# The maximum of the text softmax as a bias of per-head exponentials

## The diff under test

GpSimd no longer subtracts the maxima from the scores. ScalarE takes the exponential of each head of a tile by itself, in place, with the head's value as bias and a scale of -1. For that the keys carry a factor of -0.25 (through the two selector columns that they are multiplied by anyway), the mask is subtracted instead of added, DVE takes the minimum, and the test for fully masked rows turns its sign.

```diff
@@ GpSimd
-            def centre_steps(s, lo, hi):
-                for i in range(lo, hi):
-                    pool.wait_ge(s_max, group(s, i))
-                    m = mx[:, i, :].unsqueeze(2).to_broadcast([128, R, T])
-                    g.tensor_tensor(ps[i][:], ps[i][:], m, ALU.subtract).then_inc(s_centred, 1)
...
-                centre_steps(s, 0, 4)
...
-                centre_steps(s, 4, TS)
@@ ScalarE
             def prob(s, i):
-                act.wait_ge(s_centred, group(s, i))
-                a.activation(ps[i][:], ps[i][:], ACT.Exp, scale=SCALE).then_inc(s_prob, 1)
+                act.wait_ge(s_max, group(s, i))
+                for r in range(R):
+                    m = a.activation(ps[i][:, r, :], ps[i][:, r, :], ACT.Exp, bias=mx[:, i, r:r + 1], scale=-1.0)
+                m.then_inc(s_prob, 1)
@@ VectorE, mask_and_max
-                                m, ALU.add).then_inc(s_masked, 1)
+                                m, ALU.subtract).then_inc(s_masked, 1)
                 dve.wait_ge(s_masked, group(s, i))
-                v.tensor_reduce(mx[:, i, :], ps[i][:], AX_X, ALU.max).then_inc(s_max, 1)
+                v.tensor_reduce(mx[:, i, :], ps[i][:], AX_X, ALU.min).then_inc(s_max, 1)
@@ VectorE, padded_keys
-                v.tensor_scalar(pad_sum[:], mx[:], 0.5 * MASKED, float(PADKEYS), ALU.is_lt, ALU.mult).then_inc(s_norm[0], 1)
+                v.tensor_scalar(pad_sum[:], mx[:], -0.5 * MASKED, float(PADKEYS), ALU.is_gt, ALU.mult).then_inc(s_norm[0], 1)
@@ VectorE, selectors
-            v.tensor_scalar(sel[:, 0:1], low_rows[:], 1.0, None, ALU.add)
-            v.tensor_scalar(sel[:, 1:2], low_rows[:], -1.0, None, ALU.mult).then_inc(s_sel, 1)
+            v.tensor_scalar(sel[:, 0:1], low_rows[:], -SCALE, -SCALE, ALU.mult, ALU.add)
+            v.tensor_scalar(sel[:, 1:2], low_rows[:], SCALE, None, ALU.mult).then_inc(s_sel, 1)
```

More of the change, by code:

```diff
@@ L254, in program @@
         s_v_ps, s_va = sem("s_v_psum"), sem("s_va")
-        s_score, s_masked, s_max, s_centred, s_prob, s_pT_ps, s_pT, s_pv = (sem(f"s_{n}") for n in (
-            "score", "masked", "max", "centred", "prob", "pT_psum", "pT", "pv"))
+        s_score, s_masked, s_max, s_prob, s_pT_ps, s_pT, s_pv = (sem(f"s_{n}") for n in ("score", "masked", "max", "prob", "pT_psum", "pT", "pv"))
         def group(s, i):
```

## The computation

```python
scores = jnp.einsum('bhcqd,bhckd->bhcqk', qc, kb) / jnp.sqrt(jnp.asarray(d, q.dtype))
...
scores = jnp.where(allowed, scores, jnp.asarray(-1000000000.0, scores.dtype))
probs = jax.nn.softmax(scores, axis=-1)
out = jnp.einsum('bhcqk,bhckd->bhcqd', probs, vb)
```

## The kernel as it stood

| | before |
|---|---|
| median of 3 runs | 648.17 us (646.16 to 649.43) |
| the profiled execution | 654.36 us, span 652.5 us |
| PE busy | 585.0 us (90%), 6324 matmuls |
| PE weight load busy | 501.4 us (77%) |
| DVE busy | 366.5 us (56%), 903 instructions |
| ACT busy | 361.2 us (55%), 752 instructions |
| POOL busy | 175.8 us (27%), 235 instructions |
| 200 to 250 us | PE 47.94, DVE 34.25, ACT 29.38, POOL 19.22 us busy; PE clock 1.00 |

### One profiled run, no edit

One profiled execution on the slowest core, in us unless ns is written; L12 is line 12 of the kernel. 1 busy time (PEld: TensorE's weight loads), 2 busy tenths in 40 slices (PEclk: granted clock), 3 DMA queues, 4 the chain that ended last, 5 costly groups with the idle time before them and its releaser, 6 DMA issues. The chain is left out here.

```text
span 652.5 us, 16515 instructions
## 1 busy us (share of the span) xinstructions
PE 585.0 (90%) x6324; PEld 501.4 (77%) x6324; DVE 366.5 (56%) x903; ACT 361.2 (55%) x752; POOL 175.8 (27%) x235
## 2 busy tenths in 40 slices
PE   0598899999999999999999999899888999988996
PEld 0376777877877878878878878688776978876885
DVE  4574667766766766766765776755326335225131
ACT  0143657557557457466466466454765686773740
POOL 3442333433433433433333333321000100000000
PEclk9997999999999999999999999999968999997898
DMA  7950002002002001011001010000000000000000
GB/s 127 232 105 1 1 2 29 0 9 55 23 25 24 3 9 55 6 42 18 9 9 55 0 48 0 1 4 3 4 1 1 4 4 17 3 14 5 1 18 15
DMA packets 35910, 16.00 MB, mean 25 GB/s; under 512 B 24959, under 2 KB 35029, under 8 KB 35866
## 3 DMA queue, kind: packets, MB, share of 16 engines
q1 hardware_dynamic: 35482, 14.59, 9.8%
q0 software_dynamic: 384, 0.79, 1.0%
HBM read 14.37 MB, written 1.01 MB: 24 GB/s over the span
## 5 line engine op out<-in xcount | busy, mean ns | idle before, releaser
L407 POOL TENSOR_TENSOR ps<-ps,mx 128x512 f32<-128x512 f32 x96 | 100.1, 1043 | 212.2 <-DVE mx L839 212.2
L1341 PE MATMUL banks_m<-h1T,w 97*128 97x256 f32 (+1 forms) x384 | 93.2, 385 | 0.8 <-DVE h1T L914 0.8
L836 DVE TENSOR_TENSOR ps<-banks_s,mask 128x512 f32<-128x512 f32 x96 | 65.5, 682 | 49.3 <-PE banks_s L1269 49.3
L541 ACT ACTIVATE pT<-banks_s 128x512 f32<-128x512 f32 x96 | 53.9, 596 | 69.2 <-PE banks_s L1278 69.2
L1017 DVE TENSOR_REDUCE jmx<-banks_s 82x3 f32<-82x492 f32 x64 | 38.4, 659 | 74.7 <-PE banks_s L1456 74.7
L1341 PEld LDWEIGHTS banks_m<-h1T,w 97*128 97x128 f32 (+1 forms) x384 | 71.1, 192 | 10.8 <-DVE h1T L914 1.0
L535 ACT ACTIVATE ps<-ps 128x512 f32<-128x512 f32 x96 | 59.9, 627 | 22.2 <-POOL ps L407 22.1
L1351 PE MATMUL banks_m<-w,f 128*128 128x192 f32 x384 | 69.5, 332 | 0.0
L839 DVE TENSOR_REDUCE mx<-ps 128x4 f32<-128x512 f32 x96 | 65.9, 686 | 3.3
L1351 PEld LDWEIGHTS banks_m<-w,f 128*128 128x128 f32 x384 | 62.3, 191 | 4.7 <-issue 4.6
L1278 PE MATMUL banks_s<-ident,ps 128*128 128x128 f32 x384 | 57.4, 280 | 9.4 <-ACT ps L535 9.4
(11 more groups left out here) (202 smaller groups left out, 1032.1 us busy)
## 6 DMA issues: line engine op xcount, KB each, us to landing
w<-in_w SPq DMA_DIRECT2D x8, 576.0 KB, 4.0
ln<-in_ln SPq DMA_DIRECT2D x8, 192.0 KB, 3.0
jw<-in_jw SPq DMA_DIRECT2D x2, 576.0 KB
hid<-in_patches SPq DMA_DIRECT2D x1, 864.0 KB
out<-jout SPq DMA_DIRECT2D x8, 96.0 KB
wqk<-in_wqkv SPq DMA_DIRECT2D x8, 72.0 KB
wv<-in_wqkv SPq DMA_DIRECT2D x4, 144.0 KB
hid<-in_conv_w SPq DMA_DIRECT2D x1, 576.0 KB
```

The lines of the kernel that those rows point to most:

```text
L407: g.tensor_tensor(ps[i][:], ps[i][:], m, ALU.subtract).then_inc(s_centred, 1)
L541: a.activation(pT[i][:].rearrange("p r t -> p (r t)"), turned_bank(i), ACT.Copy).then_inc(s_pT, 1)
L836: v.tensor_tensor(ps[i][:].rearrange("p (u j) t -> p u j t", u=2), score_bank(i).rearrange("p (u j t) -> p u j t", u=2, j=2), m, ALU.add). ...
L1341: i = t.matmul(up_at(y, c)[:, q * 2 * T:(q + 1) * 2 * T], w1[0:kdim(k), k, m * 128:(m + 1) * 128], h1T[0:kdim(k), k, :], start=(k == 0), s ...
```

## On the chip

Run time went up by 3.2%.

The changed kernel took 667.24 us (median of 4 runs, 665.45 to 672.22) against 647.34 us before (646.16 to 649.43): a ratio of 1.0316, with a 95% interval of 1.0251 to 1.0381. The change made the kernel slower by 20 us. Ratios here leave disturbed executions out, while medians take all runs.

What follows compares the result with a forecast made beforehand. TensorE was taken to bound the text steps; 0.8 us more in each of about 15 overlapped steps, 12 us, less about 1 us in the first, added to 647.34 us gave 659 us, between 652 and 667.

Steps and rivals of the forecast that it cites:

- The subtraction on GpSimd ended no wait of TensorE: Text steps: the 96 GpSimd subtractions taken away have a latency that ends neither of TensorE's two waits on ScalarE.
- Four small exponentials, estimated at 1.15 us: ScalarE, per tile: four heads at 263 ns plus about 100 ns of tail take 1.15 us, 0.5 us more than before.
- 0.3 us at tile 0 and 0.5 us at tile 5: TensorE's two hand-overs per text step: +0.3 us before tile 0's transposes, +0.5 us before the next step's scores.
- the 0.24 us that were taken off: Tile 0: TensorE's existing wait for the attention rows, expected to vanish, subtracted from the extra 0.5 us.
- Slack at tiles 1 to 4: Text steps: the exponentials of tiles 1 to 4 have slack, so no time was added for them.
- Less about 1 us in the first step: First text step: about 1 us comes off the 12 us sum, since nothing else fills the chain there.
- The text term: Overlapped text steps: 0.8 us in each of about 15, 12 us, less about 1 us in the first step.

## Afterwards

### Why the prediction was right and wrong

The forecast was slower, 659 us in a range of 652 to 667 us. Measured was 667.24 us, slower as forecast, but 0.24 us beyond the range and 20 us above the kernel before where 11 were forecast.

**The main cause.** A text step has six tiles of scores, 0 to 5, of four heads each. ScalarE's exponential of a tile went from one instruction of 0.62 us to four that together last 1.26 us, and TensorE waits for it in two hand-overs of every text step: for tile 0 directly, and for tile 5 through the table load, Gelus and copies behind it in ScalarE's order. TensorE's waits grew from 0.93 to 1.77 us a step, and a steady step from 24.68 to 25.52 us, by 0.84 us, in two traces of each kernel. For 16 steps that is an estimated 13.4 us of the 20; the two profiled executions, at mean clocks of 0.971 and 0.972, have spans 14.0 us apart (652.5 and 666.5 us). The undoing shows it: with one 512-column exponential per tile and GpSimd's subtraction still gone, the steady step was 24.77 us and the kernel took 650.88 us beside 650.13 us for the kernel before; with small exponentials on tiles 1 to 4 only, again 24.77 us and 650.94 us; on tile 0 only, 24.97 us and 652.71 us beside 651.07 us; on tile 5 only, 25.33 us and 663.38 us beside 649.50 us.

**The subtraction on GpSimd ended no wait of TensorE: right.** Its 96 instructions were 100.1 us of busy time, and without them, with whole tiles that take one bias each, the time stood at 1.0006 of the kernel before (0.9963 to 1.0048). ScalarE's 22.1 us of idle time for GpSimd were not TensorE's.

**Four small exponentials, estimated at 1.15 us: too low, by 0.11 us.** The estimate drew a line through 627 ns at 512 columns without a bias, the whole length of one, and 297 ns at 164 columns with one, taken from the joint block as busy time over count. This mixed two forms, and the 297 ns was no distance between starts: three of these last 0.93 us together and one alone 0.40 us, so that they start (0.93 - 0.40) / 2 = 0.27 us apart.

```profile
525.35 0.93 ACT L625 ACTIVATE ps<-banks_s,jmx 82x164 f32<-82x164 f32 x3
```

In the changed text steps one with a bias lasts 393 ns, and 297 ns without. Eight with a bias in a row last 2.43 us, so that they start (2.43 - 0.39) / 7 = 0.29 us apart, where 0.263 was estimated: farther apart at 128 partitions and 128 columns from SBUF than those of the joint block at 82 partitions and 164 columns from PSUM. Without a bias, four lasted 0.90 us and the steady step grew by 0.28 us only. The Trainium skill, ScalarE: Activation LUTs, What ACT_TABLE_LOAD costs, states 186 ns + 0.833 ns per column with immediate operands, about 93 ns more for each pointer operand, and an overlap of about 93 ns back to back. An estimate by it is 386 ns for one and 3 x 293 + 386 = 1265 ns for four; the traces agree, with 393 ns and 1.26 us.

**0.3 us at tile 0 and 0.5 us at tile 5: right in sum, 0.8 us against 0.84 us a step, but partly by luck.** Two errors cancelled. Each tile's exponential grew by 0.64 us and not by 0.5 us. And behind tile 0 more came back than the 0.24 us that were taken off: the wait for the attention rows' transposed copy, another 0.24 us, went too. In the kernels with small exponentials on one tile only, the steady step grew by 0.20 us for tile 0 and by 0.56 us for tile 5, over the 24.77 us with none.

**Slack at tiles 1 to 4: right.** 256 small exponentials there left the steady step at the 24.77 us that it had with none.

**"Less about 1 us in the first step": not seen in the changed kernel.** From the first pair of key copies to the third, two steps, it took 50.2 and 48.8 us in two traces, against 48.7 us in both of the kernel before, and TensorE's waits for the exponentials in the first 100 us were 4.9 us against 2.5 us.

**The step that failed: the sum stopped at the text steps, and took the rest of the span as unchanged.** The text term was 11 us and should have been some 13 us; the larger miss is a term put at nothing, what TensorE's granted clock does in the joint block behind the text steps. That part of the span is not steady even in one kernel. Windows from the last key copies to the end, two traces of the kernel before and then two of the changed kernel (stretch, its length, busy us of PE, PEld, DVE, ACT and POOL with counts, granted clock, DMA share, GB/s):

```profile
397.10:652.50 255.40, 229.85 (x3577) 202.21 (x3575) 106.18 (x291) 150.64 (x376) 25.88 (x42) 0.94 0.02 6
```

```profile
397.20:646.60 249.40, 224.53 (x3577) 198.16 (x3575) 106.22 (x291) 150.76 (x376) 25.96 (x42) 0.96 0.02 6
```

```profile
409.70:666.50 256.80, 230.38 (x3577) 203.36 (x3575) 106.19 (x291) 155.15 (x400) 17.80 (x34) 0.94 0.02 6
```

```profile
408.30:669.90 261.60, 235.63 (x3577) 206.79 (x3575) 106.18 (x291) 155.47 (x400) 17.81 (x34) 0.92 0.02 6
```

The matmuls are the same 3577 each time, and the stretch is longer where the clock is lower. At 0.94 the two kernels are 1.4 us apart, and the last text step's exponentials lie in this stretch. So the joint block is not slower by itself. In the second trace of the changed kernel the clock from 510 to 540 us was 0.60, most of it at the lower of the two levels, 1.2 instead of 2.4 GHz.

Over whole runs, the mean clock was 0.971 for six runs of the changed kernel and 0.9785 for eleven of the kernel before on the same chip, and their mean spans were 666.6 and 648.0 us. Runs of the kernel before at 0.984 had spans of 645.8, 645.8 and 646.5 us, and those at 0.974 had 651.1, 650.8, 649.4 and 649.5 us, so that 0.01 of mean clock goes with an estimated 4 us; a common slope through all 129 runs whose clock is on record, with a level for each kernel on each chip, gives 5.7 us. The lower clock is then worth 3 to 4 us of the 18.6 us, and 14 to 16 us are left at equal clock, about 1 to 2 us more than 16 text steps account for. This is within what the runs scatter.

What lowers the clock stays open. The later start of the joint block alone did not do it in six runs: with the kernel before delayed by 11.8 us, the medians differed by 10.6 us and the mean clock was 0.979. A change of the text steps is still a candidate: the kernel with small exponentials on tile 5 only reached the joint block 8.8 us later and was 13.9 us slower, with clocks of 0.977, 0.971, 0.962 and 0.961, and ten runs of the kernel before with its exponentials split and no bias averaged 0.970, where the 31 runs of the kernel before beside them averaged 0.976. These are few runs with a wide scatter, and no run changed the activity of TensorE in the text steps while keeping their length, so it is a correlation and not shown.

### What to carry to other kernels

Before splitting a wide ScalarE instruction, to fold a per-group bias into it, price the four small ones by a row of the same form: same width, same kind of bias, same memory. Then look at what follows in that engine's order and not just at who reads the result. Here two thirds of ScalarE's new work cost nothing, and one tile that stands ahead of a table load, two Gelus and two copies cost most. Taking work from an engine that ends no wait brings nothing, however much of it there is; and where a later stage of the kernel runs at a clock that scatters, the range of a forecast has to hold that scatter too.

### What the runs showed of the hardware

A bias operand read from SBUF lengthens a ScalarE exponential by about the same whatever its width: 297 to 393 ns at 128 columns, 630 to 712 ns (medians) at 512. In a row of small ones, 128 columns each, the starts were 0.29 us apart with a bias and (0.90 - 0.30) / 3 = 0.20 us apart without. So one exponential of 512 columns took 0.62 us without a bias and 0.71 us with one, and four of 128 took 0.90 and 1.26 us.

What TensorE lost at a hand-over was more than the listed wait: where a wait of 0.15 us fell away, the next group of matmuls started 0.32 us sooner (0.49 instead of 0.81 us behind the one ahead of it).

The same kernel on one core of one chip had spans from 645.3 to 651.1 us in eleven runs, at mean granted clocks from 0.984 to 0.974, the five longest at 0.974 and 0.976. In two traces of it the steady text step was 24.68 us both times. Where an effect lies in one stage, the length of one step at a clock of 1.00 resolved it far better than any median, and better than a stretch that takes in steps at another clock.
